# One pipeline of 44 feed-forward tiles across four chunks of tokens, in place of a pipeline per chunk

## The chip, the cores and the metric

The kernel runs on one core of one Trainium2 chip. Times are device microseconds. Each engine (TensorE for matrix products, VectorE, ScalarE, GpSimd, and SyncE, which issues DMAs) runs its own list of instructions in order, and waits on semaphores for the others. The measure is the time of one execution. The verdict that counts is the median of several runs.

## What is computed

An adaptive-layernorm transformer layer on 2048 tokens of width 512, in float32 with tight tolerance:

```python
mod = (silu(c) @ wmod)                        # sa, ca, ga, sb, cb, gb
h = layernorm(x) * (1 + ca) + sa
x = x + ga * attention(h)                     # 16 heads, causal, then y @ w_out + b_out
h = layernorm(x) * (1 + cb) + sb
gate_up = h @ dequant_fp4(gate_up_packed)     # 512 -> 2 * 1408, a scale per group of 128 inputs
y = (silu(gate) * up) @ dequant_fp4(down)     # 1408 -> 512
x = x + gb * y / sqrt(mean(y * y) + 1e-6)
```

The change touches the last four lines, and the first out-product (`y @ w_out`) that comes before them for each chunk of tokens.

## The kernel before

**Stages.** Projections, attention (until about 752 us of the trace), feed-forward (from 758 us). The feed-forward cuts the tokens into NC = 4 chunks of C = 512, and the 1408 inner features into IT = 11 tiles of 128. A chunk has TC = 4 rows of 128 tokens; the width of 512 is KT = 4 groups of 128.

**One tile.** TensorE follows the list `TILE` (line 129): eight group sums (`group_sum`, two 512-column float16 products each, gate and up times four input groups) and, two tiles late (`LAG = 2`), four down products (`down`, three float32 products each, into the accumulators `acc_ps[0..3]`). Group sum k = 0 goes to the one bank `a_ps` and is copied out by ScalarE (`first_sum`, L772). Sums k = 1 to 3 alternate between the two banks of `d_ps`, and VectorE adds them with their scale (`add_group`, L1083). A bank must be read before TensorE writes it again, so TensorE can be two sums ahead of VectorE and no more. Then ScalarE makes the silu (L779), GpSimd multiplies by up (`hidden`, L633), ScalarE rounds the high part (`high`, L787), GpSimd subtracts to get the low part (`low`, L639), and `down` waits for that. `TILE` has two free places, `("slot", 0)` and `("slot", 1)`.

**Beside a chunk's tiles**, the next chunk is prepared, at places that tables fix by (tile, slot). `split_y` (L1036, L1038) splits the attention output in high and low part, in tile 3. `out_product` (L1451) follows in slots of tiles 5 and 6 (`PROD_AT`); VectorE adds the residual (L1044) and takes statistics (L1051). ScalarE takes the root (`deviation`, L760), VectorE normalizes (L1063) after tile 7. The transposes (L1463) go in slots of tiles 8 to 10 (`TP_AT`), and ScalarE modulates them into `ht` (L764). `split_h` (L1070, L1072) makes `h_hi`, `h_lo` after tile 10, because these tiles are single: the current chunk reads them to the end.

**Also beside them, the chunk before is finished**: the accumulators are copied to `ht` (rows 0 and 2 by VectorE, L1091, 1 and 3 by ScalarE, L794), squared (L804), the root taken (L810), scaled (`tail_norm`, L1099, after tile 2 and in tile 3), and the residual added by GpSimd (`finish`, L646, four operations in a row). `add_bias` (L626) is four more, in tile 4. GpSimd's operations of 128x512 take about 1.29 us each.

**Between chunks** every engine runs its function `chunk(i, first, last)` to its end: VectorE's `split_h` and `acc_out`, ScalarE's `acc_out`, and two more tiles of down products on TensorE with no group sums left. Chunks 1 and 2 share one hardware loop (`Fori`). The rows `x1` are two buffers, loaded by SyncE.

Of the kernel before, what the change touches and what calls it, by code (L numbers as in the profile page):

```python
# [52 lines left out]
def attention_and_feed_forward(nc, io, keep):  # L53
# [72 lines left out]
    NA, ND = IT * 2, IT * 2 * (KT - 1)  # L126
# [20 lines left out]
    with ExitStack() as ctx:  # L147
# [45 lines left out]
        h_hi = sb("h_hi_c", 174080, [P, KT, C], F16)  # L193
        h_lo = sb("h_lo_c", 178176, [P, KT, C], F16)
# [168 lines left out]
        acc_by_act = sem("acc_by_act")  # L363
        acc_by_dve = sem("acc_by_dve")
# [25 lines left out]

        def row_tile(i, t):
            return x1_rows(i, t).rearrange("p a d -> p (a d)")

        @block.sync
        def _(sp):
# [91 lines left out]
            def load_y(i):  # L487
                sp.dma_start(xy[:, :, :], io["y_cols"][:, bass.ds(i * C, C)]
                             .rearrange("(f p) s -> p f s", p=P)).then_inc(y_loaded, 16)

            def load_x(i):
                sp.dma_start(x1_rows(i, 0, TC), io["x"][bass.ds(i * C, C), :]
                             .rearrange("(t p) d -> p t d", p=P)).then_inc(x_loaded, 16)

            def tail(i, last=False):
                for t in range(TC):
                    if last and t == TC - 1:
# [3 lines left out]
                    sp.dma_start(io["out"][bass.ds(i * C + t * P, P), :], ht[:, t, :]).then_inc(out_sent, 16)  # L501

            def chunk(i, first, last):
                if not last:

                    sp.wait_ge(tp_done, i * KT + KT)
                    sp.wait_ge(y_loaded, i * 16 + 16)

                    sp.sem_inc(xy_free, 1)
                    load_y(i + 1)  # L510
                if not first:
                    tail(i - 1)
                if not last:

                    sp.wait_ge(x_loaded, i * 16 + 16)
                    sp.sem_inc(x_free, 1)
                    load_x(i + 1)
# [16 lines left out]
            chunk(0, True, False)  # L534
# [3 lines left out]
            with sp.Fori(1, NC - 1) as i:  # L538
                chunk(i, False, False)
            chunk(NC - 1, False, True)  # L540
            tail(NC - 1, True)
# [3 lines left out]
        def _(pool):  # L545
# [104 lines left out]
            def chunk(i, first, last):  # L650
                for o in range(IT + 1):
                    if o >= 1 and not (last and o == IT):
                        hidden(i, o - 1)
                        low(i, o - 1)
                    if not first and o == 3:
                        finish(i - 1)
                    if not last and o == 4:
                        add_bias(i + 1)
                    if first and o == 9:
                        for n in OVER:  # L660
                            send(n)
# [29 lines left out]
            for at in range(len(ROUND)):  # L691
# [12 lines left out]
                if at == BIAS_AT:  # L704
                    add_bias(0)
# [977 lines left out]
```

## Time and profile before

| | us |
|---|---|
| median of three runs (1120.5 to 1127.83) | 1124.6 |
| the profiled execution | 1129.74 |
| its span in the trace | 1127.6 |
| TensorE busy over the span | 1022.7 (91%) |
| VectorE / ScalarE / GpSimd busy | 808.2 / 556.4 / 254.8 |
| feed-forward, from 757.8 to the last down product, about 1118.6 | 360.8 |

The profile is one execution. A line such as L1083 is the line of the kernel that issued an instruction. A row of the timeline gives start, duration, engine, line, output and inputs, and in brackets the engine's idle time before it, with the instruction that ended it. A merged row (x4) is several in a row. The durations of matrix products overlap (they are pipelined): what one costs is the distance between starts. "Waits" adds up who waited for whom.

### The profile page before, as it was taken

The page shows a single profiled execution, that of the slowest core. Times are in us where ns is not written, and L with a number is a line of the kernel's source. Part 1 is how long each engine was busy: PE and PEld are TensorE (multiplying, and loading weights), DVE is VectorE, ACT ScalarE, POOL GpSimd, SP SyncE. Part 2 cuts the span into 40 slices and gives each one's busy share as a digit, 9 for nine tenths or more (in the row PEclk, how much of TensorE's full clock was granted, in tenths as well). Part 3 has the DMA queues.
Part 4 walks back from the last instruction along what each step waited for, and adds up shares of the span by engine and source line. Part 5 has one row for each costly group of instructions (what it writes and reads, how often), then busy time and mean ns, then how long its engine had stood idle before and what let it go on. Part 6 is the DMA issues. An engine that isn't in the chain of part 4 may idle for free.

```text
span 1127.6 us, 28787 instructions
## 1 busy us (share of the span) xinstructions
PE 1022.7 (91%) x12112; PEld 582.1 (52%) x12112; DVE 808.2 (72%) x1415; ACT 556.4 (49%) x1052; POOL 254.8 (23%) x246
## 2 busy tenths in 40 slices
PE   2989899899999999999999999989998898899896
PEld 2857566455545444454444554444653554455354
DVE  6776566688678887797778775227678778777765
ACT  4311112465765657665576666564255244424533
POOL 0000000000242111144111330003432623533443
PEclk8999899999999999999999999999999999999998
DMA  8443433543121541136410311022010201200000
GB/s 319 148 143 101 141 103 119 94 94 99 44 76 52 124 122 38 37 83 157 122 48 28 99 45 34 20 104 77 10 48 0 76 1 38 74 0 0 19 19 37
DMA packets 54173, 84.40 MB, mean 75 GB/s; under 512 B 9442, under 2 KB 29922, under 8 KB 53922
## 3 DMA queue, kind: packets, MB, share of 16 engines
q1 hardware_dynamic: 36370, 43.18, 11.9%
q10 hardware_dynamic: 12386, 19.42, 6.8%
q0 software_dynamic: 5296, 20.06, 6.2%
q8 instruction: 92, 1.51, 0.6%
q14 instruction: 29, 0.24, 0.1%
HBM read 58.52 MB, written 24.12 MB: 73 GB/s over the span
## 4 chain that ended last, share of the span: by engine, by line
PE 68%; DVE 12%; ACT 8%; DMA 6%; issue 5%; POOL 2%; SPq 0%; DVEq 0%; ACTq 0%; POOLq 0%
PE y_ps L1421 9%; PE mx_ps L1341 9%; PE sc_ps L1395 8%; PE sum_ps L1433 8%; PE qk_ps L1564 7%; PE d_ps L1482 4%; PE d_ps L1483 4%; PE f_ps L1451 4%; ACT q_st L730 3%; PE v_ps L1564 3%; ACT prob L741 2%; PE acc_ps L1500 2%; PE acc_ps L1502 2%; DMA recip<-recip_row 2%; PE acc_ps L1501 2%
## 5 line engine op out<-in xcount | busy, mean ns | idle before, releaser
L996 DVE TENSOR_REDUCE max_part<-mx_ps 128x1 f32<-128x512 f32 (+3 forms) x640 | 369.4, 607 | 97.3 <-PE mx_ps L1341 47.6
L741 ACT ACTIVATE prob<-sc_ps 128x512 f32<-128x512 f32 (+3 forms) x640 | 306.4, 534 | 205.8 <-PE sc_ps L1395 102.9
L1341 PE MATMUL mx_ps<-k_st,q_st 96*32 96x512 f16 (+3 forms) x2560 | 237.5, 352 | 19.8 <-DVE max_part L996 19.8
L1083 DVE SCALAR_TENSOR_TENSOR gu<-d_ps,sc,gu 128x512 f32<-128x512 f32 x264 | 191.4, 748 | 68.9 <-PE d_ps L1483 65.4
L1395 PE MATMUL sc_ps<-q_st,k_st 97*32 97x512 f16 (+3 forms) x2560 | 191.2, 349 | 9.0 <-ACT q_st L730 6.7
L1433 PE MATMUL sum_ps<-prob,ones 128*32 128x512 f32 (+3 forms) x1280 | 149.4, 529 | 3.3 <-issue 3.3
L1421 PE MATMUL y_ps<-prob,v_g 128*32 128x512 f32 (+3 forms) x1280 | 150.1, 535 | 2.5 <-ACT y L752 2.0
L1341 PEld LDWEIGHTS mx_ps<-k_st,q_st 96*32 96x32 f16 x2560 | 78.7, 96 | 123.2 <-DVE max_part L996 65.3
L772 ACT ACTIVATE gu<-a_ps,sc 128x512 f32<-128x512 f32 x88 | 60.6, 689 | 157.4 <-PE a_ps L1483 131.3
L1482 PE MATMUL d_ps<-h_hi_c,w_gu 128*128 128x512 f16 x264 | 102.7, 389 | 22.1 <-DVE gu L1083 21.3
L1395 PEld LDWEIGHTS sc_ps<-q_st,k_st 97*32 97x32 f16 x2560 | 73.5, 97 | 72.1 <-ACT prob L741 24.9
L1483 PE MATMUL d_ps<-h_lo_c,w_gu 128*128 128x512 f16 x264 | 100.6, 381 | 0.0
L1500 PE MATMUL acc_ps<-w_dn,h_hi 128*128 128x512 f32 x176 | 96.0, 546 | 3.6 <-POOL h_lo L639 3.6
L633 POOL TENSOR_TENSOR h<-h,gu 128x512 f32<-128x512 f32 x43 | 55.7, 1294 | 118.0 <-ACT h L779 61.7
L916 ACT ACTIVATE qf<-qk_ps,bias_qk 128x512 f32<-128x512 f32 x32 | 22.0, 689 | 119.6 <-PE qk_ps L1564 118.7
L639 POOL TENSOR_TENSOR h_lo<-h,h_hi 128x512 fp32r<-128x512 f32 x43 | 55.2, 1285 | 92.9 <-ACT h_hi L787 92.9
L1482 PEld LDWEIGHTS d_ps<-h_hi_c,w_gu 128*128 128x128 f16 x264 | 25.5, 97 | 94.7 <-DVE gu L1083 54.4
L1502 PE MATMUL acc_ps<-w_dn,h_lo 128*128 128x512 f32 x176 | 69.5, 395 | 0.0
L1501 PE MATMUL acc_ps<-w_dn_lo_sb,h_hi 128*128 128x512 f32 x176 | 69.0, 392 | 0.0
L1564 PE MATMUL qk_ps<-h_hi_a,w_hi 128*128 128x512 f32 x128 | 55.9, 437 | 8.5 <-DVE h_lo_a L1197 8.1
L1346 PE MATMUL mx_ps<-mask_qk,identb 128*32 128x128 bf16 x1024 | 63.6, 221 | 0.0
L600 POOL DMA_DIRECT2D packed<-in_packed x24 | 13.3, 556 | 209.7 <-DVE code L986 209.7
(150 smaller groups left out, 1459.7 us busy)
## 6 DMA issues: line engine op xcount, KB each, us to landing
packed<-in_packed POOLq DMA_DIRECT2D x24, 352.0 KB, 3.7
qk_parts<-qs SPq DMA_DIRECT2D x32, 256.0 KB, 2.3
mod_w<-in_wmod ACTq DMA_DIRECT2D x6, 1024.0 KB, 7.2
k_st<-qk_parts ACTq DMA_DIRECT2D x9, 512.0 KB, 5.5
q_st<-qk_parts ACTq DMA_DIRECT2D x9, 512.0 KB, 5.4
v_rows<-vf SPq DMA_DIRECT2D x16, 256.0 KB, 2.0
recip<-recip_row SPq DMA_DIRECT2D x16, 256.0 KB
y_cols<-y POOLq DMA_DIRECT2D x16, 256.0 KB, 3.1
```

What stands on the lines that cost most here:

```text
L741: nc.scalar.activation(prob[:, at % PR, j, lo(c, k):C], sc_ps[entry[0] % BR][:, lo(c, k):C], ACT.Exp).then_inc(prob_ready, 1)
L996: nc.vector.reduce_max(max_part[:, t * HG + j, b:b + 1], mx_ps[n % XR][:, 0:bank_width(c, t, b)], X)\
L1083: nc.vector.scalar_tensor_tensor(out=gu[:, o % 2, s, :], in0=d_ps[n % DB][:, :], scalar=sc_gu[:, s * IT + o, k:k + 1], in1=gu[:, o % 2, s, :],
L1341: last = nc.tensor.matmul(mx_ps[bank][strip, 0:w], q_st[s][0:ROWM, j, q0 + m * HD:q0 + (m + 1) * HD], k_st[s][0:ROWM, j, b * C:b * C + w], ...
L1395: last = nc.tensor.matmul(bank[strip, a:C], k_st[s][0:ROWM + 1, j, k * P + m * HD:k * P + (m + 1) * HD], q_st[s][0:ROWM + 1, j, c * C + a: ...
L1421: nc.tensor.matmul(y_ps[j * HD:(j + 1) * HD, a:C], v_g[g % 2][:, k, j * HD:(j + 1) * HD], prob[:, at % PR, j, a:C], start=(k == 0), stop=( ...
L1433: last = nc.tensor.matmul(sum_ps[j * HD:(j + 1) * HD, a:C], ones[:, :], prob[:, at % PR, j, a:C], start=(k == 0), stop=(k == STEPS[c] - 1) ...
L1482: nc.tensor.matmul(out[:, :], w_gu[:, k, cols], h_hi[:, k, :], start=True, stop=False)
L1483: nc.tensor.matmul(out[:, :], w_gu[:, k, cols], h_lo[:, k, :], start=False, stop=True)\
L1500: nc.tensor.matmul(acc_ps[r][:, :], h1_hi[:, t % HB, toks], w_dn[:, t, :], start=(t == 0), stop=False)
L1502: last = nc.tensor.matmul(acc_ps[r][:, :], h1_lo[:, t % HB, toks], w_dn[:, t, :], start=False, stop=(t == IT - 1))
L1564: last = nc.tensor.matmul(out[:, :], stat, mov, start=(f == 0 and m == 0), stop=(f == KT - 1 and m == 2))
```

## The change

All four chunks become one run of NT = 44 tiles. Tile n = 11 i + o works on chunk i; group sums of tile n + 1 are issued in tile n whatever the chunk, so the next chunk's first sums stand beside the last down products of the current one, which fall into tiles 0 and 1 of the next chunk. The hardware loops go.

For that, `h_hi` and `h_lo` get a second buffer; the row tiles `x1` a third; the finished rows their own tile `rows_out` instead of `ht`. The four accumulators are copied by ScalarE alone. Every side job gets a new place:

| job | before | after (tile, place) |
|---|---|---|
| copies of the accumulators | between chunks, VectorE 2, ScalarE 2 | ScalarE, from (1, 1), (1, 2), (2, 0) |
| squares of the finished rows | tiles 1, 2 | (2, 1) to (3, 2) |
| roots for RMS and for deviation | tile 2 and tile 7 | both at (5, 1) |
| `tail_norm` 0, 1, 2, 3 | after tile 2, two; (3, 1), two | (6, 3), (7, 1), (7, 2), (7, 3) |
| `finish` on GpSimd | tile 3, four | tiles 8 and 9, two each |
| `add_bias` on GpSimd | tile 4, four | tiles 1 and 2, two each |
| `split_y` 0, 1 | (3, 1), (3, 2) | (2, 1), (2, 2) |
| out-products | tiles 5, 6 | tiles 3, 4 |
| normalization | after tile 7, four | (6, 1) and (6, 2), two each |
| transposes | (8, 1) to (10, 0) | (7, 0) to (8, 1) |
| `split_h` 0 to 3 | after tile 10 | (8, 1), (8, 2), (9, 1), (9, 2) |

On VectorE, (o, k) means: behind the two additions of group k of tile o. In the last chunk nothing is prepared; only the chunk before is finished.

The core of the diff:

```diff
+    ACC_AT = {(1, 1): 0, (1, 2): 1, (2, 0): 2}
+    TAIL_AT = {(2, 1): 0, (2, 2): 1, (3, 1): 2, (3, 2): 3}
+    SPLIT_Y_AT = {(2, 1): 0, (2, 2): 1}
+    PROD_AT = {(3, 0): 0, (3, 1): 1, (4, 0): 2, (4, 1): 3}
+    ROOTS_AT = (5, 1)
+    NORM_AT = {(6, 1): (0, 1), (6, 2): (2, 3)}
+    TAIL_NORM_AT = {(6, 3): 0, (7, 1): 1, (7, 2): 2, (7, 3): 3}
+    TP_AT = {(7, 0): 0, (7, 1): 1, (8, 0): 2, (8, 1): 3}
+    SPLIT_H_AT = {(8, 1): 0, (8, 2): 1, (9, 1): 2, (9, 2): 3}
+    BIAS_ROWS_AT = {1: (0, 1), 2: (2, 3)}
+    FINISH_AT = {8: (0, 1), 9: (2, 3)}
+    NT = NC * IT
...
-        x1 = sb("x1", 187008, [P, 2 * TC, D])
+        x1 = [sb("x1_0", 187008, [P, TC, D]), sb("x1_1", 195200, [P, TC, D]), sb("x1_2", 135168, [P, TC, D])]
+        h_hi = [sb("h_hi_c0", 174080, [P, KT, C], F16), sb("h_hi_c1", 126976, [P, KT, C], F16)]
+        h_lo = [sb("h_lo_c0", 178176, [P, KT, C], F16), sb("h_lo_c1", 131072, [P, KT, C], F16)]
+        rows_out = sb("rows_out", 143360, [P, TC, D])
...
@@ SyncE
+            load_y(1)
+            for i in range(1, 3):
+                load_x(i)
...
+            for i in range(NC):
+                if i + 2 < NC:
+                    load_y(i + 2)
+                if i:
+                    tail(i - 1)
+                if i == 1:
+                    load_x(i + 2)
+            tail(NC - 1)
...
@@ GpSimd
+            def feed_forward():
+                for n in range(NT):
+                    i, o = divmod(n, IT)
+                    if n:
+                        hidden(n - 1)
+                        low(n - 1)
+                    if i < NC - 1:
+                        add_bias(i + 1, BIAS_ROWS_AT.get(o, ()))
+                    if i:
+                        finish(i - 1, FINISH_AT.get(o, ()))
+                    elif o == 7:
+                        for y_n in OVER:
+                            send(y_n)
+                finish(NC - 1, range(TC - 1))
...
@@ ScalarE
+            def acc_out(i, t):
+                if i and t == 0:
+                    act.wait_ge(out_sent, i * (16 * TC))
+                act.wait_ge(acc_ready, i * TC + t + 1)
+                nc.scalar.copy(rows_out[:, t, :], acc_ps[t][:, :]).then_inc(acc_copied, 1)
...
+                for n in range(NT + 1):
+                    i, o = divmod(n, IT)
+                    if n:
+                        silu(n - 1)
+                    between(i, o, 0)
+                    if n + 1 < NT:
+                        first_sum(n + 1, 0)
+                    if n:
+                        high(n - 1)
...
+                    between(i, o, 1)
+                    if n + 1 < NT:
+                        first_sum(n + 1, 1)
+                    between(i, o, 2)
...
@@ VectorE
+            def feed_forward():
+                for n in range(NT):
+                    i, o = divmod(n, IT)
+                    for k in range(1, KT):
+                        for s in range(2):
+                            add_group(n, s, k)
+                        if i < NC - 1:
+                            prepare(i + 1, o, k)
+                        if i and (o, k) in TAIL_NORM_AT:
+                            tail_norm(i - 1, TAIL_NORM_AT[o, k])
+                        if (n, k) == (1, 1):
+                            invert_sums(NG * NC - 1)
+                        if (n, k) == (5, 1):
+                            scale_heads(NG * NC - 1)
...
@@ TensorE
+                for n in range(NT + LAG):
+                    i, o = divmod(n, IT)
                     for kind, *which in TILE:
+                        if kind == "gu" and n + (which[1] == 0) < NT:
+                            group_sum(n + (which[1] == 0), *which)
+                        if kind == "dn" and n >= LAG:
+                            down(n - LAG, which[0])
+                        if kind == "slot" and i < NC - 1:
```

`between` holds the side jobs of ScalarE at places 0, 1 and 2 of a tile (accumulator copies, squares, the two roots, `modulate`); `prepare` holds those of VectorE for the next chunk, with residual and statistics as far behind their out-product as before. In `down`, the first tile of a chunk waits for `acc_copied` of its accumulator.

## Rows read from the trace of the kernel before

**Rows 1.** Busy time by stretch, chunks 0, 1 and 3: stretch, engines' busy us, clock.

```profile
757.80:850.90 93.10, 86.30 (x372) 48.92 (x372) 70.38 (x108) 35.18 (x54) 33.79 (x27) 0.97 0.15 54
...
850.90:946.70 95.80, 84.83 (x373) 48.33 (x372) 73.73 (x107) 39.26 (x65) 39.42 (x30) 1.00 0.10 34
...
1042.60:1118.60 76.00, 71.46 (x309) 38.00 (x308) 53.77 (x78) 36.22 (x65) 30.67 (x24) 1.00 0.04 14
```

**Rows 2.** The same view, one tile of the last chunk, with nothing prepared beside it.

```profile
1087.60:1093.89 6.29, 6.29 (x29) 3.51 (x28) 4.32 (x6) 2.42 (x6) 2.58 (x2) 1.00 0.01 3
```

**Rows 3.** Timeline of TensorE, chunk 1: an out-product's ends, one set of transposes.

```profile
888.45 0.58 PE L1451 MATMUL f_ps<-wo_hi,y_hi 128*128 128x512 f32 x1
...
891.41 0.39 PE L1482 MATMUL d_ps<-h_hi_c,w_gu 128*128 128x512 f16 x1
...
923.98 0.60 PE L1463 MATMUL f_ps<-ident,xy 128*128 128x128 f32 x4
```

**Rows 4.** Waits of TensorE over the feed-forward: us in all, times, longest.

```profile
PE d_ps L1482 <- DVE gu L1083: 21.3, 22, 3.0
PE a_ps L1482 <- ACT gu L772: 5.3, 6, 1.0
PE acc_ps L1500 <- POOL h_lo L639: 3.6, 7, 0.9
PE f_ps L1451 <- DVE y_lo L1038: 2.0, 3, 0.7
```

**Rows 5.** Timeline of TensorE, chunk 1: entry's end, y split (two), normalization.

```profile
862.81 0.49 PE L1500 MATMUL acc_ps<-w_dn,h_hi 128*128 128x512 f32 x1 [0.20 <-POOL h_lo L639]
...
876.42 0.39 PE L1482 MATMUL d_ps<-h_hi_c,w_gu 128*128 128x512 f16 x1 [2.98 <-DVE gu L1083]
...
880.76 0.39 PE L1482 MATMUL d_ps<-h_hi_c,w_gu 128*128 128x512 f16 x1 [1.46 <-DVE gu L1083]
...
921.95 0.39 PE L1482 MATMUL d_ps<-h_hi_c,w_gu 128*128 128x512 f16 x1 [1.80 <-DVE gu L1083]
```

**Rows 6.** Timeline of one undisturbed tile, last chunk: TensorE, then VectorE, then GpSimd.

```profile
1094.81 0.39 PE L1482 MATMUL d_ps<-h_hi_c,w_gu 128*128 128x512 f16 x1
...
1096.60 1.41 DVE L1083 SCALAR_TENSOR_TENSOR gu<-d_ps,sc,gu 128x512 f32<-128x512 f32 x2 [0.39 <-PE d_ps L1483]
1098.60 1.41 DVE L1083 SCALAR_TENSOR_TENSOR gu<-d_ps,sc,gu 128x512 f32<-128x512 f32 x2 [0.60 <-PE d_ps L1483]
...
1095.21 1.29 POOL L633 TENSOR_TENSOR h<-h,gu 128x512 f32<-128x512 f32 x1 [1.41 <-DVE gu L1083]
1098.81 1.29 POOL L639 TENSOR_TENSOR h_lo<-h,h_hi 128x512 fp32r<-128x512 f32 x1 [2.30 <-ACT h_hi L787]
```

**Rows 7.** Single lines of VectorE: times min/median/max in ns; copies in the lines view.

```profile
L1036 DVE CAST y_hi<-xy x12: 413/416/1408, 780.3 to 999.3; 128x512 fp32r<-128x512 f32 x12
...
L1038 DVE TENSOR_TENSOR y_lo<-xy,y_hi x12: 691/1634/1654, 780.8 to 999.8; 128x512 fp32r<-128x512 f32 x12
...
L1099 DVE SCALAR_TENSOR_TENSOR ht_c<-ht_c,rms,gate_rows x12: 740/750/1256, 869.1 to 1064.5; 128x512 f32<-128x512 f32 x12
...
L1091 DVE COPY ht_c<-acc_ps 128x512 f32<-128x512 f32 x6 | 3.8, 682 | 0.0
```

**Rows 8.** Timeline, chunk 1: GpSimd finishing rows, then VectorE from tail_norm to normalization.

```profile
875.12 6.05 POOL L646 TENSOR_TENSOR ht_c<-ht_c,x 128x512 f32<-128x512 f32 x4
...
871.78 1.92 DVE L1099 SCALAR_TENSOR_TENSOR ht_c<-ht_c,rms,gate_rows 128x512 f32<-128x512 f32 x2
...
876.95 1.41 DVE L1036 CAST y_hi<-xy 128x512 fp32r<-128x512 f32 x1
878.39 1.65 DVE L1038 TENSOR_TENSOR y_lo<-xy,y_hi 128x512 fp32r<-128x512 f32 x1
...
919.32 1.91 DVE L1063 TENSOR_SCALAR xy<-x,mv_c,rstd_c 128x512 f32 x4
```

**Rows 9.** DMA issues from 757.8: KB each, us from issue to landing.

```profile
x<-in_x SPq DMA_DIRECT2D x1, 1024.0 KB, 9.2
```

More of the change, by code:

```diff
@@ L500, in tail @@
                         sp.wait_ge(out_ready, i * TC + t + 1)
[L501 to L517, printed above, removed]
+                    sp.dma_start(io["out"][i * C + t * P:i * C + (t + 1) * P, :], rows_out[:, t, :]).then_inc(out_sent, 16)
             for at in range(len(ROUND) + FOLD + 1):
@@ L643, in finish @@
                 for t in tiles:
                     pool.wait_ge(normed, i * TC + t + 1)
-                    nc.gpsimd.tensor_tensor(ht[:, t, :], ht[:, t, :], row_tile(i, t), ALU.add).then_inc(out_ready, 1)
+                    nc.gpsimd.tensor_tensor(rows_out[:, t, :], rows_out[:, t, :], row_tile(i, t), ALU.add)\
+                      .then_inc(out_ready, 1)
             OVER = [n for n in range(NG * NC - NC, NG * NC) if START[LAST, n % NC] + STEPS[n % NC] + SEND >= len(ROUND)]
[L650 to L661, printed above, removed]
+            def feed_forward():
[12 more added lines that the diff above has]
+                finish(NC - 1, range(TC - 1))
@@ L710, in _ @@
                   .then_inc(loaded, 16)
-            chunk(0, True, False)
-            with pool.Fori(1, NC - 1) as i:
-                chunk(i, False, False)
-            chunk(NC - 1, False, True)
-            finish(NC - 1, range(TC - 1))
+            feed_forward()
         @block.scalar
@@ L951, in _ @@
                 modulate(0, f)
[L952 to L955 removed]
+            feed_forward()
             for t in range(TC):
@@ L1123, in rows_last, with prepare @@
                 dve.wait_ge(normed, i * TC + TC)
-                nc.vector.tensor_tensor(ht[:, TC - 1, :], ht[:, TC - 1, :], row_tile(i, TC - 1), ALU.add)\
+                nc.vector.tensor_tensor(rows_out[:, TC - 1, :], rows_out[:, TC - 1, :], row_tile(i, TC - 1), ALU.add)\
                   .then_inc(last_row_out, 1)
-            def chunk(i, first, last):
-                if not first:
-                    acc_out(i - 1)
-                for o in range(IT):
+            def prepare(i, o, k):
+                place = o * (KT - 1) + k - 1
+                for (tile, slot), t in PROD_AT.items():
+                    after = place - (tile * (KT - 1) + slot)
+                    if after == 0:
+                        residual(i, t)
+                    if after == 1:
+                        statistics(i, t)
+                    if after == 2 and t + 2 < TC:
+                        split_y(i, t + 2)
+                if (o, k) in SPLIT_Y_AT:
+                    split_y(i, SPLIT_Y_AT[o, k])
+                normalize(i, NORM_AT.get((o, k), ()))
+                if (o, k) in SPLIT_H_AT:
+                    split_h(i, SPLIT_H_AT[o, k])
@@ L1150, in chunk @@
-                    if not first and o == 2:
-                        tail_norm(i - 1, (0, 1))
-                    if first and o == 4:
-                        invert_sums(NG * NC - 1)
-                    if first and o == 7:
-                        scale_heads(NG * NC - 1)
-                    if not last and o == NORM_AT:
-                        normalize(i + 1)
-                if not last:
-                    split_h(i + 1)
+                            add_group(n, s, k)
+                        if i < NC - 1:
+                            prepare(i + 1, o, k)
@@ L1312, in _ @@
                     statistics(0, t)
-            normalize(0)
-            split_h(0)
-            chunk(0, True, False)
-            with dve.Fori(1, NC - 1) as i:
-                chunk(i, False, False)
-            chunk(NC - 1, False, True)
-            hidden_last(NC - 1, IT - 1)
+            normalize(0, range(TC))
+            for f in range(KT):
+                split_h(0, f)
+            feed_forward()
+            hidden_last(NT - 1)
             dve.wait_ge(gate_scaled, 1)
@@ L1522, in chunk @@
                                 out_product(i + 1, PROD_AT[at])
-                            if at in TP_AT and not last:
+                            if at in TP_AT:
                                 transposes(i + 1, TP_AT[at])
```

298 lines of the change are left out of this document (116 added, 182 removed).

## The prediction

> **What bounds the kernel now.** I read the busy time by stretch first. Feed-forward chunks 0 and 1 take 93.1 and 95.8 us, chunk 3 takes 76.0 (to its last down product), and TensorE is busy in 86.3, 84.8 and 71.5 of them [rows 1]; chunk 2 is like chunk 1 (95.9). VectorE has 70 to 74 us in the first three, so it is not full, GpSimd has 34 to 39. One undisturbed tile of the last chunk shows the pace that TensorE can hold: 6.29 us, busy throughout, with VectorE at 4.32 and GpSimd at 2.58 [rows 2]. So the tiles are bound by TensorE, and all that is to be won is the time in which it stands.
>
> How much is that? Eleven tiles are 69.2 us. A prepared chunk adds four out-products of 2.96 (891.41 - 888.45) and four sets of transposes, 0.43 each between starts (0.60 with the modelled end) [rows 3]: 11.8 + 1.7. That makes 82.7, and 4 x 69.2 + 3 x 13.5 = 317.4 for all, against 360.8 in the trace. Standing time is 43.4: 10.4 in chunk 0, 13.1 each in 1 and 2, and 6.8 in chunk 3. The waits of TensorE say for whom: VectorE's additions 21.3 us, ScalarE's copy out of the one bank 5.3, GpSimd's low part 3.6, the y split 2.0 [rows 4]; the rest is small gaps under matmuls' modelled ends.
>
> By place, in chunk 1: the entry runs from 850.9 to the first down product at 862.8 [rows 5], 11.9 us. In it are 19 group sums; from the tile, a pair is near 0.435 (6.29 less 12 down products at 0.23, over 8), so 8.3 are work and 3.6 are loss: with no down products between them the sums come faster than VectorE can add. Then `tail_norm` and the y split cost 2.98 and 1.46 of idle time [rows 5] and some 0.9 ahead of them. The normalization costs 1.80 [rows 5], the out-products about 1.2 (0.7 of it the y split [rows 4]), and the last two tiles' down products about 1.0, waiting for the low part. The sum, 13, agrees.
>
> **What the change removes.** In chunks 1, 2 and 3 the entry has down products among its sums, so 3.6 goes three times. The end of chunks 0, 1 and 2 (`split_h`, accumulator copies, two tiles of down products alone) goes with its 1.0: another 3. That is 13.8 us, the certain part. Entry to chunk 0 (about 5.4 there, with the first low-part weights still landing) and the drain after tile 43 stay. The accumulator copies leave VectorE (0.68 each, in the gap between chunks, so already counted) and cost TensorE nothing on ScalarE: the first is due in tile 2, the accumulators are ready one by one through tile 1, and ScalarE has most of each tile free. If that cover were gone, each late copy would hold `down` by its own length, under 0.7.
>
> **What it moves.** `split_h` lay in the drain, where only 1 us was lost. Now it stands in tiles 8 and 9, ahead of additions for which TensorE waits. The other jobs of VectorE are spread. What does a job of X us cost? Three cases of the trace calibrate it. Behind k = 3, 1.91 + 0.18 of normalization made 1.80 of idle: allowance 0.3. Behind k = 2, 1.41 + 1.65 made 1.46: allowance 1.5. Behind k = 1, two `tail_norm` and a split, 3.8 us (from 871.78 to 875.6), made 2.98: allowance 0.8 there, after an earlier stall; from the tile's own order I take 0.4 where none came before [rows 5, 8]. The differences are the two banks' lead.
>
> X is not the bare time. `y_hi` takes 0.41 alone and 1.41 at worst, `y_lo` 0.69 and 1.65, `tail_norm` 0.75 and 1.26 [rows 7]. The long ones lie on GpSimd's work: the four `finish` ran 6.05 us instead of 5.1 while the split ran 3.1 instead of 1.1 [rows 8]. So an operation of this kind waits for the GpSimd operation that has begun, and the other way round; the additions, reading a PSUM bank, never vary. The Trainium skill ("SBUF — State Buffer", Who interferes with whom) says that the second of the two to start stands still until the first has ended; the 1.65 of `y_lo` agrees. It counts `tensor_scalar` among the operations concerned, which no row here shows for the normalization; by that, two of its four would wait too, some 2 us a chunk more, and the sum below would end about 6 us later.
>
> GpSimd's timetable in an undisturbed tile (start 1094.81) is `hidden` at 0.4 to 1.7 and `low` at 4.0 to 5.3; VectorE is behind k = 1 at about 2.5 and behind k = 2 at 5.2 to 5.3 with a job before it, 4.5 without [rows 6]. New in tiles 1, 2, 8 and 9 are two operations of 1.25 each behind `low`, at 5.3 to 7.8, that push the next `hidden` to 1.5. So jobs behind k = 1 find GpSimd mostly idle, and jobs behind k = 2 meet `low` or the new operations. By tile, for chunk 1 or 2:
> - Tile 2, y split: X = 1.1 + 0.2, loss 0.9; then X = 1.1 + 1.1 behind k = 2, loss 1.2 (the allowance shrinks by the delay). 2.1.
> - Tiles 3, 4: order as before, 1.2.
> - Tile 6: normalization 0.2 + 0.96 behind k = 1, loss 0.9; the second pair is covered; `tail_norm` 0 behind k = 3 is 0.9 alone, up to 2.1 if `hidden` gets in first (they start within 0.1 of each other). 1.5.
> - Tile 7: about 0.2; the transposes give room.
> - Tiles 8, 9, `split_h`: 1.1 behind k = 1, loss 0 and 0.7; behind k = 2, 3.0 and 2.4 with `low` and `finish` in it, loss 1.8 and 1.3. 3.8.
>
> Together 8.8, against 13.1. Chunk 0: 5.4 entry, 3.7 in tile 2 (its tile 1 is short, so `add_bias` still runs; the split was nearly free before), 1.2, 0.9, and 1.3 in tiles 8, 9 with no `finish`: 12.5, against 10.4. Chunk 3: 1.5 for `tail_norm` and 0.7 of edges: 2.2, against 6.8. After: 12.5 + 17.6 + 2.2 = 32.3, gain 11.1. Laid on the kernel before, the same allowances give 5 to 10% more standing than there is; I take 12.5. The profiled execution would fall from 1129.7 to 1117.2. It stands 5.1 above the median of 1124.6, which gives 1112.
>
> ScalarE's two roots together save a pair of table switches, on an engine that is not the bound; behind (5, 1) the silu is late, but `high` and `low` are due a tile later. The third row buffer is worth nothing: the loads waited for nobody but GpSimd's bias, a little. But the loads now share with the bias of chunk 1, at about 771.8: x took 9.2 us from 760.2 [rows 9], so it is there with 2 us to spare. If the two loads run mixed, GpSimd waits 2 us there, once. The gathering of the last attention chunk (`invert_sums` at (1, 1)) finds its data landed. The unrolled loop runs the same instructions; I see no cost, bound 0 to 1 us.
>
> **Rivals.**
> A: the side jobs are free. If the locks miss each other, tiles cost 0.8 + 1.2 + 1.2 + 0.8 = 4.0 a chunk, 9.1 in chunk 0 and 1.5 in the last: 18.6, gain 24.8, 1100. For it: the cast `y_hi` had a median of 0.42, so most of them ran undisturbed [rows 7]. Against: `finish` and `split_h` share tiles 8 and 9.
> B: what leaves the edges comes back inside, all of it. With one more blocked operation a tile that has jobs (1 us, about 3 a chunk) the gain is 3: 1121. For it: chunk 0 gets worse already in my sum; VectorE's operations that wait make GpSimd late, and in chunk 3 a late `hidden` showed at TensorE through `a_ps` (part of 5.3 us [rows 4]). Against: in undisturbed tiles GpSimd has half its time free.
> C, slower: the exclusion decides. A chunk has 20 operations of the kind (8 y, 4 `tail_norm`, 8 `split_h`), all now in the stream for which TensorE waits. At 1.0 each unhidden [rows 7] they add 20 to 4.0 a chunk: 3 x 24 + 8 = 80, 37 us more, 1161. It passes even at 8 of 20 a chunk, and slower by 1% at 12. I count about 5. Against: behind k = 1 GpSimd is idle.
> D: the merge doesn't bring the entry's 3.6, because another wait holds tile 0 (the copies of the accumulators, or `h_lo` late): three times 3.6 back, 1123. Against: `h_lo` is done in tile 9, used at the end of tile 10.
>
> **Chances.** Forecast 0.55 (own range 1107 to 1117), A 0.15, B 0.2, C 0.05, D 0.05. Leaving out C, half of A's far side and the far part of B and D gives 1099 to 1120. A measurement of this kernel can tell 1% from no change (1113.4 and 1135.8 are the bounds). Forecast lies half below 1113.4: 0.6 of it, 0.33 to 0.36, and A's 0.15, and a little of B: 0.54 faster. Slower is most of C: 0.04. Same: 0.42.
>
> **What the profile would show.** No gap of TensorE at 11-tile boundaries, and `acc_ps` products through tiles 0 and 1. Tiles 10, 0 and 1 at 6.3 us. Idle time before L1482's successor by VectorE in tiles 2, 6, 8 and 9, with long `h_lo` (over 1.6) in 8 and 9 and their median up from 0.7. Standing time near 31 us in all; chunk 0 no shorter than before. What would make it wrong: `h_lo`, `y_lo` all at 0.7 (A), waits for `a_ps` or for the low part in tiles 1, 2, 8, 9 above 5 us (B), or a TensorE that stands in tile 2 for `acc_copied` (D).

## The result and the profile after

| | before | after |
|---|---|---|
| median | 1123.73 us (1120.5 to 1127.83) | 1110.51 us (1109.39 to 1113.64) |
| ratio, 95% interval | | 0.9885 (0.9846 to 0.9924) |
| profiled execution, span | 1129.74, 1127.6 | 1109.39, 1107.4 |
| feed-forward, first group sum to last down product | 360.7 | 345.2 |

The kernel is 13.2 us faster, 1.15%; 1112 was forecast. The profiled executions differ by 20.3 us, but 4.7 of that lies before the feed-forward starts (757.9 against 753.2). With the new kernel and the edits of it below that start lies anywhere from 751.5 to 760.3, so a difference of this size there can't be put down to the change. In the feed-forward they differ by 15.5.

Even that is not all the change's. Here are the head of the feed-forward (the first 18 group sums, to tile 2 of chunk 0) and the rest of it, in the view of busy time by stretch; the third value from the end is the granted clock. First before, two stretches that weren't cut like this ahead of the prediction:

```profile
757.90:770.90 13.00, 10.83 (x37) 3.09 (x38) 10.69 (x17) 6.63 (x10) 1.60 (x2) 0.81 0.70 256
770.90:1118.60 347.70, 316.66 (x1389) 180.43 (x1387) 260.90 (x380) 143.32 (x237) 141.69 (x110) 1.00 0.07 23
```

And after; the head is in two parts here, 1.90 and 10.00:

```profile
753.20:755.10 1.90, 1.02 (x4) 0.34 (x5) 1.86 (x4) 1.42 (x3) 0.00 (x0) 1.00 1.06 440
755.10:765.10 10.00, 8.10 (x34) 2.57 (x33) 8.67 (x14) 5.36 (x8) 1.61 (x2) 1.00 0.93 317
```

The head was run at a granted clock of 0.81 before and 1.00 after. It took 13.0 and 11.9 us. The rest, 347.7 before, is at 1.00 in both, and takes 333.3 after (its row stands with the first experiment). So the change is worth 14.4 us by the trace, the medians say 13.2, and from here on I compare kernels by the rest, which two executions of the new kernel repeat to 0.02 us (of the kernel before there is one profile).

The chunks after, as in [rows 1] (chunks 0, 1 and 3):

```profile
753.20:842.40 89.20, 80.86 (x356) 45.10 (x357) 71.24 (x107) 35.92 (x55) 32.22 (x26) 1.00 0.19 65
842.40:932.70 90.30, 83.70 (x374) 48.71 (x373) 72.74 (x105) 37.61 (x64) 40.41 (x31) 1.00 0.11 36
...
1023.00:1098.40 75.40, 73.87 (x326) 41.85 (x324) 53.86 (x75) 36.57 (x66) 33.27 (x26) 1.00 0.04 15
```

Chunk 1 takes 90.3 instead of 95.8 to 95.9, with a floor of 82.7: 7.6 us of standing. VectorE and GpSimd have as much to do as before. Of 345.2, the floor of 317.4 leaves 27.8 standing, against 43.4. TensorE's waits over the feed-forward, against [rows 4]:

```profile
PE d_ps L1460 <- DVE gu L1073: 18.6, 25, 1.7
PE f_ps L1428 <- DVE y_lo L1028: 2.0, 3, 0.7
PE a_ps L1460 <- ACT gu L764: 1.6, 2, 0.8
PE acc_ps L1479 <- POOL h_lo L632: 0.4, 1, 0.4
```

The waits that belonged to the edges are gone (`a_ps` 5.3 to 1.6, the low part 3.6 to 0.4). The wait for VectorE's additions went from 21.3 to 18.6 only, and its longest from 3.0 to 1.7: it was spread, not removed. Tile by tile in chunk 1 (tiles 0, 2, 6, 7, 8, 9 and 10; TensorE's busy time follows the length):

```profile
841.67:847.96 6.29, 6.29 (x29) 3.48 (x29) 4.32 (x7) 2.41 (x4) 2.57 (x2) 1.00 0.01 3
...
854.25:862.24 7.99, 6.63 (x29) 3.42 (x29) 7.14 (x11) 4.21 (x11) 6.67 (x6) 1.00 0.00 0
...
893.53:900.99 7.46, 6.46 (x29) 3.42 (x29) 6.65 (x12) 3.95 (x6) 2.57 (x2) 1.00 0.00 0
900.99:909.32 8.33, 7.34 (x37) 4.40 (x37) 7.99 (x11) 4.15 (x7) 2.56 (x2) 1.00 0.01 3
909.32:917.72 8.40, 7.32 (x38) 4.45 (x37) 8.28 (x12) 3.89 (x7) 5.63 (x4) 1.00 0.32 98
917.72:925.67 7.95, 6.63 (x28) 3.42 (x29) 7.45 (x11) 2.52 (x5) 5.64 (x5) 1.00 0.30 114
925.67:931.96 6.29, 6.29 (x28) 3.51 (x29) 4.67 (x7) 3.02 (x5) 2.98 (x3) 1.00 0.67 225
```

Tiles 10, 0 and 1 run at 6.29: the boundary of two chunks can no longer be seen. Tiles 7 and 8 hold two sets of transposes each, so 7.15 is their own length. (Tiles 3 and 4, with two out-products each, have 11.87 and 12.78.) What is lost stands in tile 2 (1.7), 6 (1.2), 7 (1.2), 8 (1.25) and 9 (1.7), each time beside jobs of VectorE and mostly beside extra work of GpSimd (6.67, 5.63, 5.64 busy, against 2.57). Chunk 2 has the same lengths to 0.02.

How such a loss comes about is to be seen in tile 8. VectorE first, then GpSimd:

```profile
912.22 0.69 DVE L1062 TENSOR_TENSOR h_lo_c<-ht_c,h_hi_c 128x512 f16<-128x512 f32 x1
912.83 1.47 DVE L1073 SCALAR_TENSOR_TENSOR gu<-d_ps,sc,gu 128x512 f32<-128x512 f32 x2
914.21 1.09 DVE L1060 CAST h_hi_c<-ht_c 128x512 f16<-128x512 f32 x1
915.34 1.66 DVE L1062 TENSOR_TENSOR h_lo_c<-ht_c,h_hi_c 128x512 f16<-128x512 f32 x1
916.92 2.19 DVE L1073 SCALAR_TENSOR_TENSOR gu<-d_ps,sc,gu 128x512 f32<-128x512 f32 x3
```

```profile
913.75 1.28 POOL L632 TENSOR_TENSOR h_lo<-h,h_hi 128x512 fp32r<-128x512 f32 x1 [2.22 <-ACT h_hi L779]
914.99 3.14 POOL L639 TENSOR_TENSOR rows_out<-rows_out,x 128x512 f32<-128x512 f32 x2
```

The first split of the tile, behind k = 1, runs bare (its `h_lo` is the 0.69 at 912.22). The second, behind k = 2, doesn't. `h_hi` takes 0.42 alone and 1.09 here: it starts inside GpSimd's low part and ends 0.27 after that (915.30 against 915.03). `h_lo`, 0.69 alone, waits out the first of the two `finish` and ends at 917.0. The two `finish` take 3.14, where two additions of that size take 2.52 elsewhere. So 1.1 us of work held VectorE for 2.8, and the two banks cover only part of it.

### The profile page after: what moved, and what is told of

It is laid out like the page before. It is cut to its first block, busy times and chain, and to the rows that moved or that the text cites. A ratio compares the mean times of both kernels' runs of the same rounds, so it can differ in the third digit from the quotient of the medians.

```text
span 1107.4 us, 28229 instructions
## 1 busy us (share of the span) xinstructions
PE 1017.5 (92%) x12112; PEld 582.8 (53%) x12112; DVE 807.9 (73%) x1409; ACT 553.7 (50%) x1054; POOL 257.6 (23%) x246
## 4 chain that ended last, share of the span: by engine, by line
PE 71%; DVE 11%; ACT 7%; issue 6%; DMA 5%; SPq 0%; POOL 0%; DVEq 0%; ACTq 0%; POOLq 0%
PE mx_ps L1318 9%; PE y_ps L1398 9%; PE sc_ps L1372 9%; PE sum_ps L1410 9%; PE qk_ps L1544 7%; PE d_ps L1460 4%; PE d_ps L1461 4%; PE f_ps L1428 4%; DVE gu L1073 3%; ACT q_st L722 3%; PE v_ps L1544 3%; PE acc_ps L1481 3%; PE acc_ps L1480 3%; PE acc_ps L1479 3%; ACT prob L733 2%
## 5 line engine op out<-in xcount | busy, mean ns | idle before, releaser
L1073 DVE SCALAR_TENSOR_TENSOR gu<-d_ps,sc,gu 128x512 f32<-128x512 f32 x264 | 190.8, 746 | 56.1 <-PE d_ps L1461 54.8
L1460 PE MATMUL d_ps<-h_hi_c,w_gu 128*128 128x512 f16 x264 | 102.2, 387 | 19.0 <-DVE gu L1073 18.6
L1479 PE MATMUL acc_ps<-w_dn,h_hi 128*128 128x512 f32 x176 | 100.4, 570 | 0.4 <-POOL h_lo L632 0.4
L1460 PEld LDWEIGHTS d_ps<-h_hi_c,w_gu 128*128 128x128 f16 x264 | 25.4, 96 | 88.8 <-DVE gu L1073 43.4
```

The costliest lines, as they stand in the source:

```text
L1073: nc.vector.scalar_tensor_tensor(out=gu[:, n % 2, s, :], in0=d_ps[m % DB][:, :], scalar=sc_gu[:, s * IT + n % IT, k:k + 1], in1=gu[:, n % ...
L1460: nc.tensor.matmul(out[:, :], w_gu[:, k, cols], h_hi[i % 2][:, k, :], start=True, stop=False)
L1479: nc.tensor.matmul(acc_ps[r][:, :], h1_hi[:, n % HB, toks], w_dn[:, t, :], start=(t == 0), stop=False)
```

## Experiments

Each kernel below is the new kernel with one edit. All figures called "the rest" are from tile 2 of chunk 0 to the last down product.

**1. The new kernel again**, on the chip of the next three.

> The changed kernel once more, on the chip of the three experiments beside it, so that they can be laid against it. Its feed-forward took 345.2 us in its profile (753.2 to 1098.4). Both theories expect the same again: about 1110, within 0.5%.

Measured: 1109.34 us, ratio 0.9867 (0.9838 to 0.9895) to before on this chip (1123.06).

```profile
767.30:1100.60 333.30, 313.02 (x1389) 181.42 (x1387) 259.96 (x372) 141.06 (x239) 144.78 (x110) 1.00 0.06 22
```

The row of the first execution, to lay beside it:

```profile
765.09:1098.40 333.31, 313.02 (x1389) 181.43 (x1387) 260.03 (x372) 140.94 (x239) 144.68 (x110) 1.00 0.06 22
```

The two executions agree to 0.01 us, so a difference of 0.1 in the rest can be read. The head took 12.0 here, at 1.00.

**2. The edges put back**, all side jobs left at their new places.

```diff
-                for n in range(NT + LAG):
-                    i, o = divmod(n, IT)
+                for i, o in [(i, o) for i in range(NC) for o in range(IT + LAG)]:
+                    n = i * IT + o
+                    for s in range(2) if o == 0 else ():
+                        group_sum(n, s, 0)
...
-                        if kind == "gu" and n + (which[1] == 0) < NT:
+                        if kind == "gu" and o + (which[1] == 0) < IT:
...
-                        if kind == "dn" and n >= LAG:
+                        if kind == "dn" and o >= LAG:
...
```

(and ScalarE's `first_sum` of a chunk's first tile behind its last `high`, to suit.)

> Undoes the merge alone: TensorE again finishes the last two tiles of down products of a chunk before it starts the next chunk's sums, and ScalarE takes the first copies of a chunk after it; all new places, buffers and unrolling stay. Ledger theory (the gain is the edges): an entry of 3.6 us and a wait of about 1 us come back at three edges, 10.8 + 3 = 13.8: feed-forward 359 us, time 1124, the whole gain gone. Rival 1 (the gain is the new places of the side jobs, or the loops' end, and the edges were hidden anyway): under 5 us, time at most 1115. The tiles 2 and 6 to 9 keep their standing time under either.

Measured: 1127.02 us over ten executions, ratio to before 1.0024 (1.0004 to 1.0044).

```profile
760.30:773.80 13.50, 11.44 (x38) 3.13 (x38) 10.76 (x18) 7.01 (x11) 1.65 (x2) 0.78 0.85 309
773.80:1123.70 349.90, 318.30 (x1389) 180.18 (x1387) 262.38 (x373) 141.67 (x239) 144.76 (x110) 1.00 0.06 20
```

The rest is 16.6 us longer than in the new kernel, so the whole gain goes with the merge. One boundary in TensorE's timeline:

```profile
853.30 0.50 PE L1483 MATMUL acc_ps<-w_dn,h_hi 128*128 128x512 f32 x1 [0.84 <-POOL h_lo L632]
...
857.61 0.39 PE L1464 MATMUL a_ps<-h_hi_c,w_gu 128*128 128x512 f16 x1 [0.84 <-ACT gu L764]
...
859.58 0.38 PE L1464 MATMUL d_ps<-h_hi_c,w_gu 128*128 128x512 f16 x1 [0.50 <-DVE gu L1077]
...
863.41 0.39 PE L1464 MATMUL d_ps<-h_hi_c,w_gu 128*128 128x512 f16 x1 [0.26 <-DVE gu L1077]
```

Each of the three engines holds TensorE once or more. The last tile, the drain, and tiles 0 and 1 take 23.05 us here, against 3 x 6.29 = 18.87: 4.2. Tile 2 then takes 9.88 instead of 7.99 in chunks 1 and 2, and 6.73 instead of 6.29 in chunk 3: VectorE comes out of the entry behind, and where tile 2 also has the y split there is no lead left to cover it. So a boundary costs 6.1, 6.1 and 4.6, together 16.8. The expectation had tile 2 keep its standing time; there it missed.

The kernel before, whose tile 2 has no y split, paid less for the same boundary. Its tile 10, drain and tiles 0 and 1, then its tile 2:

```profile
838.42:862.00 23.58, 20.75 (x89) 10.67 (x88) 19.79 (x29) 9.32 (x18) 7.05 (x6) 1.00 0.15 50
862.00:868.75 6.75, 6.54 (x28) 3.43 (x28) 4.79 (x7) 5.25 (x11) 3.24 (x3) 1.00 0.00 0
```

Its tile 10 holds a set of transposes, so 19.3 of the 23.58 are work: 4.3, and 0.46 in tile 2. Over the three boundaries, the last a little shorter, that is 14.1. Take the boundaries off the rest, and 333.6 are left of the kernel before, 333.1 of this one, 333.3 in the new one. So the 14.4 us are the boundaries as the kernel before paid for them. All that the change does besides (new places, buffers, copies, unrolled loops) comes to nothing within 0.5 us. That this kernel is slower than the one before, 349.9 against 347.7, lies in its boundaries, 2.7 us dearer, all of it in the two tiles 2 that now have the y split.

**3. GpSimd's extra work left out**, its semaphores kept.

```diff
-                        add_bias(i + 1, BIAS_ROWS_AT.get(o, ()))
+                        for t in BIAS_ROWS_AT.get(o, ()):
+                            if t == 0:
+                                pool.wait_ge(x_loaded[(i + 1) % 3], (i + 1) // 3 * 16 + 16)
+                            pool.sem_inc(bias_added, 1)
...
-                        finish(i - 1, FINISH_AT.get(o, ()))
+                        for t in FINISH_AT.get(o, ()):
+                            pool.wait_ge(normed, (i - 1) * TC + t + 1)
+                            pool.sem_inc(out_ready, 1)
```

> Leaves out GpSimd's add_bias for chunks 1 to 3 and its finish for chunks 0 to 2 (only the semaphores are raised), so that the output lacks the bias in three chunks and the residual in three; everything else stands. Exclusion theory (what TensorE still stands for is mostly VectorE waiting behind these GpSimd operations): the second y split of chunks 1 and 2 loses 0.85 less, tile 2 of chunk 0 loses 2.4 of its 3.2 less, tiles 8 and 9 lose 0.7 in place of 2.9, the last chunk 0.3 less: 2.4 + 3.0 + 3.0 + 0.3 = 8.7 us, time near 1102, and h_lo, y_lo at 0.69 to 1.1 in the profile. Rival 2 (the jobs are too long for the two banks' lead, whoever else runs): under 2 us, time at least 1108.

Measured: 1102.67 us, ratio 0.9808 (0.9779 to 0.9838).

```profile
768.10:1093.30 325.20, 312.28 (x1389) 181.41 (x1387) 251.59 (x372) 140.98 (x239) 110.59 (x86) 1.00 0.07 22
```

```profile
PE d_ps L1465 <- DVE gu L1078: 10.8, 18, 1.2
```

```profile
L1067 DVE TENSOR_TENSOR h_lo_c<-ht_c,h_hi_c 128x512 f16<-128x512 f32 x16 | 11.1, 692 | 0.5
```

The rest is 8.1 us shorter, though no instruction of VectorE or TensorE was changed: VectorE's busy time fell by 8.4 (260.0 to 251.6), and `h_lo` has its bare 692 ns on average, where it had 933. Tiles 8 and 9 fell to 7.43 and 7.03, tile 2 to 7.03; tile 7, beside which neither job lies, stayed at 8.33. Could it be GpSimd's own work, coming sooner without the extra operations? No: of TensorE's waits only that for the additions fell, from 18.6 to 10.8, while those for `a_ps` and the low part stayed at 1.6 and 0.4. So 8.1 of the 27.8 standing are the exclusion between VectorE and those 24 operations of GpSimd.

**4. Accumulators copied by both engines**, VectorE taking rows 0 and 2 at (1, 2) and (1, 3).

```diff
-    ACC_AT = {(1, 1): 0, (1, 2): 1, (2, 0): 2}
+    ACC_AT = {(1, 2): 1, (2, 0): 3}
+    ACC_DVE_AT = {(1, 2): 0, (1, 3): 2}
...
```

> Undoes one part: accumulators 0 and 2 are copied by VectorE again (behind (1, 2) and (1, 3)), 1 and 3 by ScalarE. Ledger theory: 0.68 behind k = 2 is within the lead of 1.5, 0.68 behind k = 3 is 0.3 to 0.4 over it, three times: 0 to 1.2 us more, time 1110 to 1112, the same within what can be measured. Rival 3 (the move to ScalarE carries part of the gain): the six copies of 0.68 come back on the path, 4.1 us, time 1114 or more.

Measured: 1110.61 us, beside 1109.34 for the new kernel on the same chip, ratio to before 0.9867 (0.9831 to 0.9904).

```profile
754.20:767.70 13.50, 11.45 (x39) 3.15 (x38) 10.81 (x18) 7.03 (x11) 1.61 (x2) 0.78 0.86 313
767.70:1101.00 333.30, 313.03 (x1389) 181.19 (x1387) 263.31 (x378) 138.54 (x233) 144.70 (x110) 1.00 0.06 21
```

Nothing: the rest is 333.3 in both. The 1.5 us by which this execution's feed-forward is longer are in its head, at a clock of 0.78, and the copies aren't in the head. That ScalarE has all four copies is worth nothing here: tiles 1 and 2 keep their 6.29 and 7.99.

**5. `add_bias` out of tile 2**, its second pair in tile 3. (In chunk 0 rows 1 to 3 go there.) This kernel and the next three ran on another chip than experiments 1 to 4; the kernel before takes 1124.09 on it, the new kernel wasn't run there.

```diff
-    BIAS_ROWS_AT = {1: (0, 1), 2: (2, 3)}
+    BIAS_ROWS_AT = [{1: (0,), 3: (1, 2, 3)}, {1: (0, 1), 3: (2, 3)}, {1: (0, 1), 3: (2, 3)}]
...
```

> GpSimd's add_bias in other tiles: rows 2, 3 in tile 3 in place of tile 2; in chunk 0 only row 0 stays in tile 1 and three go to tile 3. Nothing else changes. Exclusion theory: tile 2 of chunks 1 and 2 loses 0.85 less each, tile 2 of chunk 0 about 2 less: 3.5 us, time near 1107. Rival 2 (job lengths, not GpSimd): no change. A third: the bias comes too late for the residual of tile 3, and 1 to 3 us are lost there.

Measured: 1105.59 us, ratio 0.9837 (0.9819 to 0.9854) to before on this chip.

```profile
764.90:1094.30 329.40, 312.55 (x1389) 181.43 (x1387) 255.68 (x372) 140.95 (x239) 142.74 (x110) 1.00 0.06 22
```

3.9 us. Tile 2 fell from 7.99 to 7.15 in chunks 1 and 2, and from 10.12 to 7.86 in chunk 0, and tile 3 stayed at 11.87: the same additions of GpSimd cost TensorE nothing beside out-products.

**6. `tail_norm` into tiles 4, 5 and 7, `finish` out of tiles 8 and 9** (in chunks 1 and 2 to tiles 7 and 10), the RMS root on its own at (4, 0).

```diff
-    TAIL_NORM_AT = {(6, 3): 0, (7, 1): 1, (7, 2): 2, (7, 3): 3}
+    RMS_ROOT_AT = (4, 0)
+    TAIL_NORM_AT = {(4, 2): 0, (5, 1): 1, (5, 2): 2, (7, 1): 3}
...
-    FINISH_AT = {8: (0, 1), 9: (2, 3)}
+    FINISH_AT = [{}, {7: (0, 1), 10: (2, 3)}, {7: (0, 1), 10: (2, 3)}, {8: (0, 1), 9: (2, 3)}]
...
```

(`tail_norm` also goes ahead of the other jobs of its place.)

> The finishing of the chunk before moves: root for RMS at (4, 0), tail_norm at (4, 2) ahead of the residual, (5, 1), (5, 2), (7, 1), and GpSimd's finish in tiles 7 and 10 in place of 8 and 9 (8 and 9 stay in the last chunk). Exclusion theory: the 1.03 of tile 7 (tail_norm behind k = 3 waits for hidden) goes twice and 1.4 of the last chunk once, and in tiles 8, 9 the 1.24 and 0.92 behind k = 2 fall to about 0.2: 2 x 2.8 + 1.3 = 7 us, time near 1103.5. Rival 2: the loss moves with the jobs, under 2 us. A third: one more pair of table switches on ScalarE (2.6 us in tile 4) makes hidden late and takes 1 to 3 us back.

Measured: 1102.92 us, ratio 0.9804 (0.9779 to 0.9829).

```profile
767.40:1093.20 325.80, 312.57 (x1389) 181.38 (x1387) 253.74 (x372) 146.47 (x243) 140.91 (x110) 1.00 0.06 22
```

7.5 us, the largest single step. Tile 7 fell from 8.33 to 7.16 (its own length), tile 8 from 8.40 to 7.43, tile 9 from 7.95 to 7.02; tile 6 fell by 0.37, tile 5 rose by 0.25, and the last chunk gave 1.1. Two moves are in this one edit, but they lie in different tiles: 8 and 9 have the lengths that they had without any `finish` (experiment 3), and 6 and 7 are `tail_norm`'s. Two roots apart cost ScalarE 5.4 us more of busy time (141.1 to 146.5) that TensorE never saw.

**7. The y split of row 2 earlier**, from (3, 3) to (3, 2), where it stands ahead of the residual of row 1. Row 3 stays.

```diff
                     if after == 0:
+                        if t % 2:
+                            split_y(i, t + 1) if t + 1 < TC else None
                         residual(i, t)
...
-                    if after == 2 and t + 2 < TC:
-                        split_y(i, t + 2)
+                    if after == 2 and t == 1:
+                        split_y(i, 3)
```

> One job moved: the y split of row 2 goes from (3, 3) to (3, 2), ahead of the residual of row 1, where VectorE stands for the out-product. Ledger theory: the 0.84 that TensorE waits for y_lo before the third out-product goes, three times: 2.5 us, time near 1108. Rival: the residual comes 1.1 later and holds the additions behind it, no gain.

Measured: 1106.51 us, ratio 0.9853 (0.9816 to 0.9889).

```profile
766.30:1096.90 330.60, 312.33 (x1389) 181.67 (x1387) 257.33 (x372) 141.01 (x239) 144.72 (x110) 1.00 0.06 22
```

2.7 us: the wait for `y_lo` (2.0 in [rows 4] and in the new kernel alike) is gone from the waits, and tile 4 has 11.87 like tile 3, where it had 12.77.

**8. The last three together.**

> The three moves of e4, e5 and e6 together. If the losses are separate places of one stream, their gains add up: 3.5 + 7 + 2.5 = 13 us, time near 1097.5. If one place's slack fed the other, less: 8 us, 1102.

Measured: 1096.2 us (1093.62 to 1099.18), ratio 0.9749 (0.9722 to 0.9776): 2.5% under the kernel before.

```profile
766.90:1088.30 321.40, 312.00 (x1389) 181.68 (x1387) 252.10 (x372) 146.76 (x243) 139.66 (x110) 1.00 0.06 22
```

```profile
PE d_ps L1463 <- DVE gu L1074: 8.6, 18, 0.8
```

The rest is 11.9 shorter than in the new kernel. The parts add up to 3.9 + 7.5 + 2.7 = 14.1; of the 2.2 missing, tile 3 has 0.73 a chunk, where it lost nothing with any of the parts measured alone. The wait for additions is 8.6, from 18.6, and none is longer than 0.8. Since no piece of work was taken out, this much of what stood was a question of place. The trace shows where the 0.73 come from, in chunk 1 (VectorE, GpSimd, then TensorE's first sum of tile 4):

```profile
868.98 1.42 DVE L1027 CAST y_hi<-xy 128x512 fp32r<-128x512 f32 x1
870.44 1.65 DVE L1029 TENSOR_TENSOR y_lo<-xy,y_hi 128x512 fp32r<-128x512 f32 x1
...
868.83 2.71 POOL L620 TENSOR_TENSOR x<-x,gab 128x512 f32<-128x512 f32 x2
...
873.40 0.39 PE L1463 MATMUL d_ps<-h_hi_c,w_gu 128*128 128x512 f16 x1 [0.57 <-DVE gu L1074]
```

The y split that experiment 7 moved runs inside the two additions that experiment 5 moved: 3.1 us in place of the 1.1 that it has in experiment 7 alone (0.39 and 0.69), and the residual and the group additions stand behind it. It is the meeting of the two, neither by itself.

## Why the prediction came out as it did

The forecast case happened, at 1110.5 for 1112, and by the first half of the mechanism forecast: the merge gives the edges back. The second half, that the new places inside cost more than the old ones (29.6 us standing beside the edges before, 32.3 after), came out smaller. It was 29.3 before and 27.8 after, and 1.2 of the difference is the clock in the head. The exclusion is there (experiment 3), but the kernel before paid about as much inside its chunks. Several terms of the sum were off, mostly in the direction of too little gain.

The agreement of the end figures is in part luck. The sum was for the profiled execution, 1117.2, and that came out at 1109.4; the 5.1 us by which the profile before lay above its median were taken off as if they would stay, and the new profile lies 1.1 under its own.

- **Edges, 13.8 us, "the certain part".** 14.1 in the kernel before, as worked out in experiment 2. The price was right for a tile 2 without a y split; with one behind it a boundary costs 6.1 instead of 4.6, since the entry and tile 2 share VectorE's lag. The sum of what stands after the change doesn't contain this term; it was too high by the ones that follow.
- **Allowances and entry of chunk 0, 5.4.** It was 4.0: 11.85 us for 18 group sums at 0.435. Before it was 5.2, at a clock of 0.81 against 1.00. The edits above whose heads ran at 0.78 to 0.80 have 13.2 to 13.6 us there too, with the new kernel's code, so the difference is the clock. I took one execution's head as a property of the code. 1.2 us.
- **Tile 2, 2.1 a chunk**: 1.7. In chunk 0 3.7: 3.8. The mechanism as stated: `y_lo` at (2, 2) took 1.66 beside the bias.
- **Tiles 3, 4, 1.2 a chunk**: 0.2, and 0.35 in tile 5. The stalls themselves are 1.2 (0.88 in tile 4 for the y split, 0.35 in tile 5), as said, but the floor already held part of them: its 2.96 for an out-product is 0.17 above what tile 3 shows ((11.87 - 6.29) / 2 = 2.79), 0.7 for four. So 0.7 a chunk was counted twice. (By the right floor the standing time is 29.8 after and 45.4 before; the differences stay.)
- **Tiles 6 and 7, 1.5 + 0.2**: 1.2 + 1.2. Here the forecast was too low by 0.7, and tile 7, where "the transposes give room", has most of what was missing; the timeline below shows why.
- **Tiles 8 and 9, 3.8**: 2.9. Behind k = 1 the split ran bare in both tiles, and behind k = 2 it took 2.8 and 2.4, for 3.0 and 2.4: as said. TensorE stood less for it than was said: tile 8 lost 1.25 for 1.8, tile 9 1.66 for 2.0. In chunk 0, with no `finish`, 1.0 for 1.3.
- **Chunk 3, 2.2**: 2.3, with 1.6 in tile 7 for `tail_norm` (1.5).

By chunk that is 10.4, 7.6, 7.6 and 2.3 = 27.9, where 12.5, 8.8, 8.8 and 2.2 stood, 32.3. The correction from 11.1 to 12.5 ("allowances overestimate") went in the right direction; the trace has 14.4.

VectorE in tiles 6 and 7, chunk 1, then GpSimd, then TensorE:

```profile
896.18 1.38 DVE L1054 TENSOR_SCALAR xy<-x,mv_c,rstd_c 128x512 f32<-128x512 f32 x2
...
901.59 1.85 DVE L1082 SCALAR_TENSOR_TENSOR rows_out<-rows_out,rms,gate_rows 128x512 f32<-128x512 f32 x1
...
904.69 0.74 DVE L1082 SCALAR_TENSOR_TENSOR rows_out<-rows_out,rms,gate_rows 128x512 f32<-128x512 f32 x1
```

```profile
895.53 1.29 POOL L626 TENSOR_TENSOR h<-h,gu 128x512 f32<-128x512 f32 x1 [3.02 <-ACT h L771]
...
901.61 1.28 POOL L626 TENSOR_TENSOR h<-h,gu 128x512 f32<-128x512 f32 x1 [2.20 <-ACT h L771]
```

```profile
898.28 0.39 PE L1460 MATMUL d_ps<-h_hi_c,w_gu 128*128 128x512 f16 x1 [1.00 <-DVE gu L1073]
...
904.16 0.39 PE L1460 MATMUL d_ps<-h_hi_c,w_gu 128*128 128x512 f16 x1 [0.99 <-DVE gu L1073]
```

The two normalizations at 896.18 take 1.38, where before four took 1.91 ([rows 8]): the first began inside `hidden`. And `tail_norm` 0 takes 1.85 instead of 0.74, because `hidden` starts within 0.02 of it and goes first (it has its bare 1.28, though its row starts the later): the bad end of "0.9 alone, up to 2.1 if `hidden` gets in first". The place of the loss is tile 7, since the sum held up is the next one.

The Trainium skill ("SBUF — State Buffer", Who interferes with whom) counts `tensor_scalar` among the operations that can contend with GpSimd, and the prediction had 6 us more for that in all. The trace agrees: the rows of L1054 have minima of 529 ns and maxima of 920, which before had at most 568, and two of the four in a chunk are long, as it had it. The price was too high, though: 0.4 each, since what was left of GpSimd's operation was short, about 2 us of VectorE's time over three chunks, and tile 6 lost 1.2 where 0.9 was forecast for the first pair.

Single lines of VectorE after (times min/median/max in ns):

```profile
L1062 DVE TENSOR_TENSOR h_lo_c<-ht_c,h_hi_c x16: 691/693/1656, 752.1 to 1013.6; 128x512 f16<-128x512 f32 x16
```

```profile
L1082 DVE SCALAR_TENSOR_TENSOR rows_out<-rows_out,rms,gate_rows x12: 732/1048/1862, 901.6 to 1074.8; 128x512 f32<-128x512 f32 x12
```

```profile
L1054 DVE TENSOR_SCALAR xy<-x,mv_c,rstd_c x16: 529/541/920, 747.6 to 989.9; 128x512 f32<-128x512 f32 x16
```

A sign in the prediction was wrong: the median of `h_lo` was to rise from 0.7. It stayed at 0.69. Its mean even fell, from 1052 ns to 933: in the kernel before it had maxima of 1661 too, between chunks, where TensorE waited for it 0.2 us in all. The median of `tail_norm` rose, from 0.75 to 1.05 ([rows 7]).

**Rivals.** A (jobs free, 1100) is refuted: 27.8 us stand where it had 18.6, and experiment 3 gets 8.1 from the locks alone. B (all comes back, 1121) is refuted too: the low part and `a_ps` never hold tiles 1, 2, 8 or 9 for long, they have 0.4 and 1.6 over all, and the gain is 13.2 and not 3. C (the exclusion decides, 1161): its mechanism is real but short; over the whole run the low parts and `tail_norm` take 1113, 933 and 1173 ns on average instead of 691, 691 and 740, so 16 x 0.42 + 16 x 0.24 + 12 x 0.43 = 16 us of blocked time; with casts and normalizations (601, 513 and 664 ns instead of 415, 415 and 541) 22. That is not the 60 of 20 operations a chunk. By the same count the kernel before has 16 (1110, 1052, 873 and 560 ns for `y_lo`, `h_lo`, `tail_norm` and `y_hi`). So the change added 6 us to the time for which VectorE is blocked, and the two banks cover some of it. D (the copies hold tile 0): tile 0 has 6.29, and experiment 4 shows the copies to be as cheap when VectorE has two of them.

Of the parts priced at nothing: the accumulator copies are confirmed by experiment 4. For the bias of chunk 1, GpSimd went from `low` into it without a pause, so x was there. The third row buffer and the second `h_hi`, `h_lo` couldn't be undone alone: the first group sums of a chunk are issued while the old `h` is still read, and a bias would wait for a load that its own engine's later `finish` sets free. So what they are worth without the merge wasn't tried.

## What to carry to other kernels

Where the bound engine runs on a lead of two buffers, the price of a side job is what it takes beyond the lead at its place, so a stage boundary, where the lead is used up, can be worth more than its own gap: here 4.2 at the edge and 0.4 to 1.9 in the tile behind it, by the jobs that stand there. After such a merge look at each tile's length against the undisturbed one, and move the jobs that lie on another engine's operations: that gave 12 us more with no work removed, beside the merge's 14.4. And compare two profiles from a point at which the granted clock is the same in both.

## What I hadn't expected of the hardware

- The clock of the first 12 to 13 us of the feed-forward differs from execution to execution, with nearly the same instructions. In the 8 us ahead of it TensorE is busy for 3.8 to 4.8 and waits 3.2 in one piece for the first normalization. The mean granted clock of the head is 1.00 in three of the ten profiled executions told of here (the new kernel twice, experiment 7), 0.96 in one, 0.78 to 0.81 in six; in the head of experiment 4 it is 0.50 (1.2 GHz) for the first 5.0 us and full (2.4 GHz) towards the end. The head takes 11.8 to 12.0 us at 1.00 and 13.0 to 13.6 at 0.78 to 0.81. That is as much as some of the edits are worth. The new kernel itself was profiled twice and had 1.00 both times; that the others differ by chance and not by their edits is inferred from the edits lying behind the head.
- Of two GpSimd operations in a row the second doesn't go ahead of a VectorE operation that waits already: in tile 8 (rows above) `h_lo` ends at 917.00, the two `finish` at 918.13, and they take 3.14 in place of 2.52. So VectorE waits out one operation and then has its turn, and GpSimd waits in between. The longest `h_lo` is 1656 ns, about its own 691 and three quarters of one addition of GpSimd.
- The additions (L1073, one input from PSUM) never take more than 0.753 us with GpSimd busy beside them, while the same kind of instruction with all inputs from SBUF (L1082) takes up to 1.86.
